# A language-model tower on one core: later second embedding, other engines for a few steps, and a reordered issue at both ends

### What is the reference?

```python
e0, e1 = E0[tokens], E1[tokens]                       # two embeddings of 75
p0, p1 = e0 @ W0 + b0, e1 @ W1 + b1                   # stacked as projected
alphas = softmax(projected @ Wa + ba, over the two)
h = sum(projected * alphas)                           # [8, 512, 64]
x = layernorm(h)                                      # attention: 8 heads, rank 32
attn = softmax((x Q_h)(x K_h)^T / sqrt(64))           # [512, 512] for each head
h = h + sum over heads (attn @ x) @ VO_h
f = gelu(layernorm(h) @ W1 + b1)                      # 256 wide, exact gelu
probs = softmax(f @ Wg + bg)                          # 8 experts, the best one is taken
h = h + probs[best] * (f @ Wd[best] + bd[best])
```

### What does the change do?

The offsets of all work now stand in one table, WHEN, by name. MOVED holds exceptions for single rows: the second row's (b = 1) `e0_t`, `e1_t`, `p0`, `p1` and logits come three steps later, its alphas, blend, first layernorm, `xa`, `x_t`, `q0`, `k0` two steps later; the seventh row's (b = 6) `y1` comes one step later. Every row's gather is issued two steps earlier (-18 for -16) and waits for the transposes of the row before it (`filled["e1_t"]` at b, formerly b - 1). In the tables `y1` moves behind `x_t` and `vo3`, and `row2` up to `row1`.

The two memsets of `kst` with -1.0 go from DVE to POOL, behind the first gather. For row 0 the blend runs on DVE, and DVE copies `e1_t` where ACT did. The last row's last `accumulate_heads` runs on DVE. POOL's `inverse_std` of the second layernorm stands ahead of the mixes of a step. PE no longer waits at its start for `const_ready` and `wa_ready` but ahead of `p0` of row 0.

Stacking copies the two high parts as soon as ACT has written them and the low part after DVE. The keys of heads 4 to 7 of row 0 go from the ACT queue to SP. ACT loads the gelu table behind the last exponential of attention.

```diff
-FIRST, LAST = -17, GR * B + 15
-STACK_AT, OUT_AT = -6, 20
+FIRST, LAST = -19, GR * B + 15
 BEFORE = (
-    ("y1", 16), ("x_t", -8), ("vo30", 9), ("vo31", 9), ("e0_t", -14), ("e1_t", -14), ("vo00", 3), ("vo01", 3),
+    ("x_t", -8), ("vo30", 9), ("vo31", 9), ("y1", 16), ("e0_t", -14), ("e1_t", -14), ("vo00", 3), ("vo01", 3),
...
 BEHIND = (
-    ("row1", 0), ("q0", -8), ("k0", -8), ("y2", 17), ("row2", 2), ("y3", 18), ("p0", -13), ("p1", -13),
+    ("row1", 0), ("row2", 2), ("q0", -8), ("k0", -8), ("y2", 17), ("y3", 18), ("p0", -13), ("p1", -13),
...
+OTHERS = {
+    "gather": -18, "logits": -12, "alpha": -11, "blend": -11, "moments0": -10, "power0": -10, "normal0": -9, "xa": -9,
+    "moments1": 10, "power1": 10, "normal1": 11, "route": 15, "out": 20}
...
+MOVED = {(name, 1): 3 for name in ("e0_t", "e1_t", "p0", "p1", "logits")}
+MOVED.update({(name, 1): 2 for name in ("alpha", "blend", "moments0", "power0", "normal0", "xa", "x_t", "q0", "k0")})
+MOVED["y1", B - 2] = 1
+def due(s, name):
+    return [b for b in range(B) if GR * b + WHEN[name] + MOVED.get((name, b), 0) == s]
...
+        def stack_queries(eng, b, h):
+            stack_free(eng, b, h)
+            eng.wait_ge(high_ready[f"q{h // HG}"], b + 1)
+            stack_rows(eng, b, h, qst, raw_q, 0, 0)
+            stack_rows(eng, b, h, qst, raw_q, 2, 0)
+            eng.wait_ge(emptied[f"q{h // HG}"], b + 1)
+            stack_rows(eng, b, h, qst, raw_q, 1, 1)
...
                         stack_queries(sp, b, h)
-                        if b > 0:
+                        if b > 0 or h >= HG:
                             stack_keys(sp, b, h)
...
-            at_least(pool, filled["e1_t"], b - 1)
+            at_least(pool, filled["e1_t"], b)
...
-        def mix_embeddings(pool, b):
-            pool.wait_ge(alpha_ready, b + 1)
+        def mix_embeddings(eng, b):
+            eng.wait_ge(alpha_ready, b + 1)
+            ops = GP if b > 0 else nc.vector
...
+            ops = GP if b < B - 1 or p < PAIRS - 1 else nc.vector
...
                     gather(pool, b)
+                    if b == 0:
+                        for n in range(2):
+                            GP.memset(kst[n][3 * R:3 * R + 2, :, :].bitcast(FP32), -1.0).then_inc(minus_ready, 1)
+                            pool.wait_ge(minus_ready, n + 1)
...
+                if s == GR * B - 1:
+                    act.preload_act_table_set(GELU)
...
             for n in range(2):
-                V.memset(kst[n][3 * R:3 * R + 2, :, :].bitcast(FP32), -1.0).then_inc(ones_ready, 1)
                 V.memset(xa[n][:, :, C - 1:C], 1.0).then_inc(ones_ready, 1)
...
+                for b in due(s, "acc3"):
+                    if b == B - 1:
+                        accumulate_heads(dve, b, PAIRS - 1)
+                for b in due(s, "e1_t"):
+                    if b == 0:
+                        dve.wait_ge(const_ready, 3)
+                        dve.wait_ge(filled["e1_t"], 1)
+                        V.tensor_copy(rows_t[0:EMB, 1, :], bank("e1_t", 0)[0:EMB, :]).then_inc(emptied["e1_t"], 1)
...
             pe.wait_ge(ident_ready, 2)
-            pe.wait_ge(const_ready, 3)
-            pe.wait_ge(wa_ready, 3)
...
                     for b in due(s, f"p{n}"):
+                        if b == 0 and n == 0:
+                            pe.wait_ge(const_ready, 3)
+                            pe.wait_ge(wa_ready, 3)
                         embed_proj(pe, b, n)
```

More of the change, by code:

```diff
@@ L35 @@
 EXP_LN = "natural_log_exp_and_others"
+GELU = "gelu_and_others"
 QO, KO, FO, WCOLS = 0, 256, 512, 768
-FIRST, LAST = -17, GR * B + 15
-STACK_AT, OUT_AT = -6, 20
-def due(s, when):
-    b, rest = divmod(s - when, GR)
-    return [b] if rest == 0 and 0 <= b < B else []
+FIRST, LAST = -19, GR * B + 15
 BEFORE = (
-    ("y1", 16), ("x_t", -8), ("vo30", 9), ("vo31", 9), ("e0_t", -14), ("e1_t", -14), ("vo00", 3), ("vo01", 3),
+    ("x_t", -8), ("vo30", 9), ("vo31", 9), ("y1", 16), ("e0_t", -14), ("e1_t", -14), ("vo00", 3), ("vo01", 3),
     ("x2_t", 12), ("row3", 4), ("vo10", 5), ("vo11", 5), ("row0", -2), ("vo20", 7), ("vo21", 7))
 BEHIND = (
-    ("row1", 0), ("q0", -8), ("k0", -8), ("y2", 17), ("row2", 2), ("y3", 18), ("p0", -13), ("p1", -13),
+    ("row1", 0), ("row2", 2), ("q0", -8), ("k0", -8), ("y2", 17), ("y3", 18), ("p0", -13), ("p1", -13),
     ("q1", -4), ("k1", -4), ("hid0", 13), ("hid1", 13), ("gate", 14), ("y0", 15))
-WHEN = dict(BEFORE + BEHIND)
+OTHERS = {
+    "gather": -18, "logits": -12, "alpha": -11, "blend": -11, "moments0": -10, "power0": -10, "normal0": -9, "xa": -9,
+    "moments1": 10, "power1": 10, "normal1": 11, "route": 15, "out": 20}
+OTHERS.update({f"stack{h}": h - 6 for h in range(H)})
+OTHERS.update({f"{name}{p}": 2 * p + at for name, at in (("parts", -2), ("shift", -2), ("ctx", 2), ("acc", 3)) for p in range(PAIRS)})
+OTHERS.update({f"mix{j}": 16 + j for j in range(J)})
+WHEN = {**dict(BEFORE + BEHIND), **OTHERS}
+MOVED = {(name, 1): 3 for name in ("e0_t", "e1_t", "p0", "p1", "logits")}
[3 more added lines that the diff above has]
+    return [b for b in range(B) if GR * b + WHEN[name] + MOVED.get((name, b), 0) == s]
 def claims(s, table):
-    return [(name, b) for name, when in table for b in due(s, when)]
+    return [(name, b) for name, _ in table for b in due(s, name)]
 CLAIMS = [use for s in range(FIRST, LAST) for table in (BEFORE, BEHIND) for use in claims(s, table)]
@@ L447, in _ @@
                     for which in "qk":
-                        for b in due(s, WHEN[f"{which}{g}"]):
+                        for b in due(s, f"{which}{g}"):
                             split_high(act, b, g, which)
-                            if b == 0 and which == "k":
-                                for h in range(g * HG, (g + 1) * HG):
+                            if b == 0 and g == 0 and which == "k":
+                                for h in range(HG):
                                     stack_keys(act, b, h)
                 for n in range(2):
-                    for b in due(s, WHEN[f"p{n}"]):
+                    for b in due(s, f"p{n}"):
                         proj_out(act, b, n)
-                for b in due(s, WHEN["hid0"]):
+                for b in due(s, "hid0"):
                     if b == 0:
@@ L461, in _ @@
                     act.preload_act_table_set(EXP_LN)
-                for b in due(s, WHEN["gate"]):
+                for b in due(s, "gate"):
                     gate_weights(act, b)
@@ L663, in _ @@
                         for p in range(PAIRS):
-                            for b in due(s, 2 * p - 2):
+                            for b in due(s, f"parts{p}"):
                                 shift_parts(dve, b, p)
@@ L700, in _ @@
                 for j in (0, 2, 3):
-                    for b in due(s, WHEN[f"y{j}"]):
+                    for b in due(s, f"y{j}"):
                         y_out(dve, b, j)
@@ L870, in _ @@
                     context(pe, (s - 1) // GR, (s - 1) % GR * 2 + 1)
-                for b in due(s, WHEN["row1"]):
+                for b in due(s, "row1"):
                     shift_row(pe, b, 1)
+                for b in due(s, "row2"):
+                    shift_row(pe, b, 2)
                 for which in "qk":
-                    for b in due(s, WHEN[f"{which}0"]):
+                    for b in due(s, f"{which}0"):
                         if b == 0:
@@ L896, in _ @@
                     gate(pe, b)
-                for b in due(s, WHEN["y0"]):
+                for b in due(s, "y0"):
                     experts(pe, b, 0)
```

153 lines of the change are left out of this document (78 added, 75 removed).

### What does the profiler show before the change?

The page is one execution under the profiler, slowest core; times in us unless marked ns, Lnnn a source line. Parts: engine busy times, 40 slices in busy tenths (PEclk is TensorE's granted clock), DMA queues, the critical chain, the costliest instruction groups (busy, mean ns, idle before and its releaser), DMA issues.

```text
span 524.5 us, 7109 instructions
## 1 busy us (share of the span) xinstructions
PE 465.0 (89%) x1920; PEld 249.1 (47%) x1920; DVE 346.3 (66%) x896; ACT 236.1 (45%) x449; POOL 200.2 (38%) x295
## 2 busy tenths in 40 slices
PE   1338799999899999989998999999999999989575
PEld 1325545455455455535554555545554554435251
DVE  7316766977766877767777777687777766823425
ACT  1121355465634465535643474446553653482030
POOL 4321401351305922383318620592237115611814
PEclk9998599999889999999999899999999999997957
DMA  6052313332221223122323222222312331000000
GB/s 140 0 144 50 86 47 83 81 101 61 63 61 47 70 72 76 36 66 69 74 50 87 61 66 68 52 67 69 77 37 67 78 75 41 9 11 0 0 11 10
DMA packets 24850, 30.94 MB, mean 59 GB/s; under 512 B 9196, under 2 KB 11500, under 8 KB 24812
## 3 DMA queue, kind: packets, MB, share of 16 engines
q1 hardware_dynamic: 22124, 26.46, 20.2%
q0 software_dynamic: 1536, 2.46, 2.1%
q10 hardware_dynamic: 1152, 1.57, 1.2%
HBM read 3.99 MB, written 1.05 MB: 10 GB/s over the span
## 4 chain that ended last, share of the span: by engine, by line
PE 71%; POOL 7%; DVE 6%; issue 5%; ACT 4%; DMA 3%; ACTq 3%; SPq 0%; POOLq 0%; DVEq 0%
PE ctx_ps L745 21%; PE s_ps L725 10%; PE st_ps L734 10%; PE sh_ps L815 10%; PE sh_ps L792 4%; PE sh_ps L769 4%; PE sh_ps L807 3%; DMA rows<-emb,idx 3%; ACTq L194 3%; PE sh_ps L773 2%; PE sh_ps L752 2%; POOL rows L264 2%; ACT L461 2%; PE sh_ps L774 2%; DVE kst L637 1%
## 5 line engine op out<-in xcount | busy, mean ns | idle before, releaser
L360 ACT ACTIVATE prob<-st_ps 128x512 f32<-128x512 f32 x256 | 138.8, 595 | 140.5 <-PE st_ps L734 138.9
L486 DVE TENSOR_REDUCE neg_max<-s_ps 128x1 f32<-128x512 f32 x256 | 164.3, 683 | 37.9 <-PE s_ps L725 37.1
L745 PE MATMUL ctx_ps<-prob,xa 128*64 128x512 f32 x512 | 141.2, 630 | 0.0
L725 PE MATMUL s_ps<-kst,qst 96*128 96x512 f32 x256 | 112.1, 481 | 3.5 <-DVE neg_max L486 3.4
L734 PE MATMUL st_ps<-qst,kst 98*128 98x512 f32 x256 | 86.8, 417 | 5.1 <-ACT prob L360 3.8
L725 PEld LDWEIGHTS s_ps<-kst,qst 96*128 96x128 f32 x256 | 47.1, 198 | 71.0 <-issue 37.2
L291 POOL TENSOR_TENSOR zsum<-z 128x256 f32<-128x256 f32 x32 | 23.4, 731 | 134.1 <-DVE z L569 133.7
L815 PE MATMUL sh_ps<-wd,hid 128*128 128x512 f32 x128 | 64.4, 633 | 0.3 <-DVE z L569 0.3
L734 PEld LDWEIGHTS st_ps<-qst,kst 98*128 98x128 f32 x256 | 49.8, 197 | 27.6 <-ACT prob L360 12.5
L745 PEld LDWEIGHTS ctx_ps<-prob,xa 128*64 128x64 f32 x512 | 25.7, 136 | 37.8 <-issue 29.6
L613 DVE TENSOR_TENSOR yb<-sh_ps,bg_bd_s 128x512 f32<-128x512 f32 x32 | 22.1, 689 | 29.6 <-PE sh_ps L815 25.3
(11 more groups left out here) (84 smaller groups left out, 495.2 us busy)
## 6 DMA issues: line engine op xcount, KB each, us to landing
qst<-raw_q SPq DMA_DIRECT2D x192, 64.0 KB, 2.0
kst<-raw_k SPq DMA_DIRECT2D x168, 64.0 KB, 2.0
kst<-raw_k ACTq DMA_DIRECT2D x24, 64.0 KB, 2.1
qst<-shift_t SPq DMA_DIRECT2D x64, 4.0 KB
out<-res SPq DMA_DIRECT2D x8, 128.0 KB, 1.8
rows<-emb,idx POOLq DMA_INDIRECT x32, 3.2
wd<-WdT SPq DMA_DIRECT2D x1, 512.0 KB, 5.4
w_raw<-weights SPq DMA_DIRECT2D x2, 192.0 KB, 3.8
```

What stands on the lines that cost most here:

```text
L360: AC.activation(prob[:, t % P_BUFS, :], st_ps[t % ST_BANKS][:, :], ACT.Exp, scale=-1.0).then_inc(p_done, 1)
L486: V.tensor_reduce(neg_max[:, n:n + 1], s_ps[(NT * b + n) % S_BANKS][:, :], AX.X, ALU.min).then_inc(max_done, 1)
L725: PE.matmul(s_ps[k % S_BANKS][:, :], qst[b % 2][0:3 * R, h, c * P:(c + 1) * P], kst[b % 2][0:3 * R, h, :], start=True, stop=True).then_inc ...
L745: last = PE.matmul(ctx_ps[d * C:(d + 1) * C, :], xa[b % 2][:, c, :], prob[:, (2 * m + d) % P_BUFS, :], start=(c == 0), stop=(c == J - 1))
```

### How fast was the old version?

| | us |
|---|---|
| median of 3 runs | 524.7 |
| lowest and highest run | 522.36 and 526.05 |
| profiled execution, its own time | 526.36 |
| span of the profiled execution | 524.5 |
| PE busy in the span | 465.0 (89%) |
| DVE, ACT, POOL busy | 346.3, 236.1, 200.2 |

### What was expected?

PE was taken to bound the middle, and chains with no engine full the two ends. Start 6.2, middle 5.8 and end 2.0 sum to 14.0 us, giving 510.7 for the median of 524.7; range 504 to 516.5.

### What happened to the run time?

Change in run time: -3.1%.

The changed kernel takes 506.07 us (median of 5 runs, 506.01 to 509.85) against 524.7 (5 runs, 520.64 to 528.56): a ratio of 0.9685, 95% interval 0.9640 to 0.9729. The forecast was 510.7 with a range of 504.0 to 516.5. The profiled execution of the changed kernel took 509.85 with a span of 508.0; that is 3.78 above its median, where the one of before was 1.66 above.

What follows compares the result with a forecast made beforehand.

Steps and rivals of the forecast that it cites:

- The start: Row 0 to `scores_t`: first scores 8.5 us earlier, 2.3 given back in the lead-in, 6.2 won.
- DVE was held: Row 0's embedding: DVE's `vox` copies wait for POOL's memsets, so `p1` ends 1.5 us late instead of 1.5 early.
- Step 3: Start, row 0: the blend on DVE takes 1.23 us and saves 0.73.
- Steps 4 and 6: Start: high parts first save 0.74 us; twelve key DMAs moved to SP's queue cost zero, up to 2 late in range.
- freeing DVE: Start, rival: POOL's memsets don't hold DVE, part 1 gives 1.5 us instead of costing 1.5; 507.7, chance 0.22.
- the slow price for the second row's embedding: Lead-in: the second row's `p0`, `p1` take 3.65 us between the eleventh and twelfth score.
- I keep the whole 5.8: Middle: PE's waits for gathered rows go with the earlier gather, 5.8 us won, 2 to 7 in the range.
- the rival of another wait: Middle: another wait, likely exponentials or mixes, replaces the gather's; only 1.5 of 5.8 us won, 515; chance 0.17.
- 2.0 was forecast for `inverse_std`: End: the last `inverse_std` needs only the moments and the `y1` mix, starting at 493.7 instead of 495.70.
- `y1` and gelu: End: DVE's copies keep the later `y1`'s gain in the moments to 0.1 us; the gelu table wins nothing.
- that rival: End: PE's idle stretch shrinks to about 4.4 us and the clock stays high, saving 4.3; 506.4, chance 0.1.

Runs made afterwards that it cites:

- the control: The changed kernel once more, unedited, run beside three experiments on the same chip: 506.6 us, ratio 0.9628 to the kernel before.
- the early gather alone: The kernel before with only every gather two steps earlier, waiting for the transposes of the row before it: 520.18 us, ratio 0.9875.
- the new order: The changed kernel with the last moments on DVE ahead of the seventh row's y1 and y2 copies, its y1, y2, y3 and a mix later: 499.41 us, ratio 0.9509.

### Why was the prediction right, and which terms were off?

**The start was right by its steps; that its sum came out to the hundredth is luck.** 6.2 was forecast and 6.19 measured, with 8.06 first won (8.5) and 1.87 given back in the lead-in (2.3). But the control, the same program, won 9.66. DVE was held, as taken: the copy at 12.95 ends with the memset, and without a memset beside it such a copy takes 0.15. Not seen was that the cast of `w_hi` can be held too, for 3.4, when it starts behind the memset; in the profiled execution this was covered in part, since the copies of DVE wait for the second memset anyway (1.12 at the first scores). Step 3, the blend on DVE, took 20.29 to 21.43, and the layernorm began 1.21 after the alphas against 1.96: 0.75 for the forecast 0.73. Steps 4 and 6 stood: the first key issue at 30.55 comes right after `raw_k`'s high part (29.93 + 0.60), and from the first scores to 62 PE's waits behind them are 2.5 for DVE's maxima and none for a DMA of SP. What freeing DVE is worth stays open: 3.0 was worked out, and with the memsets later `scores_t` comes 0.56 or 4.03 earlier, by which execution of the changed kernel it is set beside. The forecast took the slow price for the second row's embedding (3.65). This execution had it (3.52), the control did not (2.02); that it can be either, worth 1.5, was in no term.

**The middle was mis-sized.** Its step "I keep the whole 5.8" had the mechanism right: the wait is gone, and nothing took its place (the rival of another wait, 515, fell). But the stage gave 8.56, and 7.84 after 0.88 was given back ahead of it and 0.16 won behind, both above the 2 to 7 allowed for it. Idle time explains 6.24 of the 8.56, which is the 5.8 and 0.5 of a wait for DVE's maxima. The other 2.3 is busy time of the same 1172 matmuls. The row had shown a part of it: busy 55.76 there, and 54.05 in the undisturbed row after. I had mentioned that loss of clock and given it no price. This is what stands around its wait in the kernel before:

```profile
287.87 0.90 PE L761 MATMUL sh_ps<-ident,rows 128*75 128x128 f32 x5 [2.19 <-DMA rows<-emb,idx]
...
288.00:292.00 4.00, 4.00 (x12) 1.49 (x13) 1.73 (x9) 1.90 (x4) 3.61 (x7) 0.57 0.01 2
```

Row by row the busy time fell by 1.5, 0.4, 1.7 and 0.1 and rose by 1.4 in the fifth row. Only the 1.7 belongs to the row of that wait. In the first row of the kernel before (0.94) and in the first and the fifth of the changed one (0.97 each; 0.54 from 360 to 363.5) the clock fell with no long wait for `rows` ahead of it. That the waits bring a loss about is supported, not shown. The one wait of about 2 us in the kernel before and the one in the kernel with the gather put back are both followed by it, while 2.0 in two pieces, at 229 to 231, is not; and the early gather alone lost 4.7 in a row without any wait for `rows`. What makes the clock fall in those other rows is open.

**The end was right in mechanism and nearly in size.** 2.0 was forecast for `inverse_std`; it comes 2.07 earlier, and the end is 2.47 shorter. That the moments would be stuck behind DVE's copies of `y1` and `y2` stands in the timeline (475.15 done, 478.03 begun) and was lifted in an experiment. `y1` and gelu are worth nothing, as said. The sum of the last heads on DVE was not given a gain of its own, and without the move of `inverse_std` it has none (28.37 behind the table load against 27.10 before): it must be done, though, for `inverse_std` to win (2.9 is lost without it).

**The clock at the end** did not stay up in the changed kernel, as the text against that rival said: 4.71 of idling, then 3.55 for the gate. So the median's nearness to that rival's 506.4 is no sign for it. The rival's price was nearly right all the same. Where the idling shrinks to 1.61, 3.7 beyond the order's own 3.1 comes out; 4.3 was worked out.

**The rest of the 4.6 us** between forecast and median: 16.5 instead of 14.0 was measured between the profiled spans (2.5), and the profiled execution lies 3.78 above its median instead of 1.66 (2.1). The control, another execution of the same program, has `scores_t` 3.47 earlier and the first table load 2.95 earlier (131.36 against 134.31), so that such a difference can come from the start; whether it did in the five timed runs is open.

### What carries over to other kernels?

When a wait of a full engine is removed, set its stage beside an undisturbed one of the same instructions too, and not the wait alone: here 5.8 of waits went with 8.6 of time, since the same matmuls had also run slower. How much of that comes back is uncertain, since the clock fell in other rows too. In a drain or a lead-in, ask of each engine's program order what stands ahead of the one instruction that the chain needs: `rstd` moved by 2.9 to 3.3 with each reorder on POOL and DVE, while moves of work that stands beside it moved nothing. And look at how long PE idles in a drain: when the new order cut the idling from 4.71 to 1.61, the clock stayed up, the same matmuls behind it ran faster, and 6.8 was won where the order alone would give 3.1.

### What did the runs show of the hardware?

- A GpSimd memset, which reads nothing, held one-input copies and casts of VectorE to its end: 3.92 for a cast that takes 0.56 when it starts 0.17 ahead of it and 0.68 with none running, 2.23 and 3.08 for a 4-column copy that takes 0.15 or 0.17 alone. The Trainium skill (SBUF — State Buffer, Who interferes with whom) says that copies and casts can take a port pair shared with GpSimd and then one waits for the other's whole instruction, the order of issue deciding; these rows agree. A subtraction of two tiles beside a memset was not held: `vox`'s took 0.42 in the control, begun at 11.78, and 0.42 with no memset running.
- A granted clock of 1.00 early in a trace is no proof of the upper level. In the changed kernel's profile it stands at 1.00 from 34.09 to 51.49, where the second row's sixteen embedding matmuls took 3.52. With the memsets later the same sixteen took 3.51 at a granted clock of 0.50 (41.37 to 44.88), and in the control 2.02, at 0.94 (43.68 to 45.70). In the first of these the durations tell the clock, not its column.
